# Step 14 of a pipelined body: the expert choice behind the tile, the softmax product between choice and weights, Tanh between the halves, stores later

### What does this kernel compute?

```python
h = _L0_tok_ref(x, L0_tok_w)                         # weighted sum of pairs of tokens
h = h + attention(_layernorm(h), ...)                # 12 heads, 187 tokens
h = h + ffn(_layernorm(h), ...)

# attention: q, k, v and the scores are rounded to 8 bits; then
x_int = jnp.maximum(x_int - max(x_int), n * x0_int)
q = jnp.floor(x_int / x0_int)
r = x_int - x0_int * q
z = r * (r + b_int) + c_int
exp_int = jnp.maximum(jnp.floor(z * jnp.exp2(n - q)), 0.0)   # the "product"
exp_sum = jnp.sum(exp_int, axis=-1, keepdims=True)            # the "sum"
ratio = jnp.round(exp_sum / jnp.maximum(exp_int, 1.0))
...                                                           # rounded to powers of two
# ffn
g = t @ gate_w.T + gate_b
vals, idx = jax.lax.top_k(g, 4)                               # the "choice"
w = jax.nn.softmax(vals, axis=-1) / 4                         # the "weights"
h = _swiglu(jnp.einsum('th,ehf->tef', t, w1) + b1)
y = jnp.einsum('tei,eih->teh', h, w2) + b2
out = jnp.einsum('teh,te->th', y, full_w) * 4
```

### What was edited?

- DVE, step 14: before, the order was choice, expert tile, one rounding, weights, softmax product and sum. Now it is tile, rounding, choice, product, weights, sum. The product has become a function of its own, with the same operations.
- ACT, step 14: Tanh, which lies between choice and weights, is issued ahead of the two activations of the tile's second half (L782, L784), behind its Gelu (L704).
- DVE, step 18: the output of the block before is added ahead of the step's tile and no longer behind it.
- SP: the stores of that output are issued 4 steps later.

```diff
--- before.py
+++ after.py
@@ -491,7 +491,7 @@
                     d, f = ffn_at(k, t)
                     if runs(d):
                         load_w(d, f)
-                    if f == Y_LAG and runs(d - 1):
+                    if f == 2 * Y_LAG and runs(d - 1):
                         store(d - 1)
                     if t == 5:
                         if runs(k + 2):
@@ -774,6 +774,9 @@
                             S.copy(wT32[cp][:], B_M[0:EXPERTS, 0:COLS]).then_inc(c_wT.sem, 1)
                             S.activation(wTs[cp][:], B_M[0:EXPERTS, 0:COLS], ACT.Copy, scale=-1.0 / WSCALE
                                          ).then_inc(c_wT.sem, 1)
+                    if t == 14 and runs(k - 1):
+                        sc.wait_ge(*c_dve.at(k - 1, C_D))
+                        S.activation(gt[:], gd[:], ACT.Tanh, scale=0.5).then_inc(c_tanh.sem, 1)
                     if runs(d):
 
 
@@ -783,10 +786,6 @@
                         sc.wait_ge(*d_v.at(d, f))
                         S.activation(lin[f % LRING][:], lin[f % LRING][:], ACT.Relu, scale=-1.0, bias=roof[:]
                                      ).then_inc(d_cap.sem, 1)
-
-                    if t == 14 and runs(k - 1):
-                        sc.wait_ge(*c_dve.at(k - 1, C_D))
-                        S.activation(gt[:], gd[:], ACT.Tanh, scale=0.5).then_inc(c_tanh.sem, 1)
 
                     if t % 8 in SHIFT_STEPS:
                         for b, g in front_at(k, t):
@@ -1145,12 +1144,18 @@
                 V.tensor_tensor(xq[:], sc16[:], xq[:], ALU.add).then_inc(sem, 1)
 
 
-            def softmax_sum(b, g):
+            def softmax_exp(b, g):
 
                 f = NB * g
                 sem = b_back.sem
                 ve.wait_ge(*b_sq.at(b, g))
                 V.scalar_tensor_tensor(ee[:], ee[:], cc(CP), q1[:].bitcast(bf16), ALU.add, ALU.mult).then_inc(sem, 1)
+
+
+            def softmax_sum(b, g):
+
+                f = NB * g
+                sem = b_back.sem
                 ve.wait_ge(*b_back.at(b, f + B_E))
                 V.tensor_reduce(rsum[:], ee[:], AX.X, ALU.add).then_inc(sem, 1)
                 ve.wait_ge(*b_back.at(b, f + B_SUM))
@@ -1286,14 +1291,12 @@
 
             def body(k, par):
                 for t in range(STEPS):
-                    if t == 14 and runs(k - 1):
-                        c_top(k - 1)
+                    d, f = ffn_at(k, t)
+                    if f == Y_LAG and runs(d - 1):
+                        block_out(d - 1)
                     d, f = ffn_at(k, t - TILE_LAG)
                     if runs(d):
                         tile(d, f)
-                    d, f = ffn_at(k, t)
-                    if f == Y_LAG and runs(d - 1):
-                        block_out(d - 1)
                     if t == 5 and runs(k + 1):
                         stage_a_pool(k + 1, (par + 1) % 2, (par + 1) % 2)
                     if t == 8 and runs(k + 1):
@@ -1309,12 +1312,17 @@
                     if t in (2, 10) and runs(k - 1):
                         attention_out(k - 1, 1 + t // 10)
                     if t == 14 and runs(k - 1):
-                        c_weights(k - 1)
+                        c_top(k - 1)
                     for part, when, at in ((softmax_max, 0, front_at), (softmax_power, 2, back_at),
-                                           (softmax_quotient, 4, front_at), (softmax_sum, 6, front_at)):
+                                           (softmax_quotient, 4, front_at), (softmax_exp, 6, front_at)):
                         if t % 8 == when:
                             for b, g in at(k, t):
                                 part(b, g)
+                    if t == 14 and runs(k - 1):
+                        c_weights(k - 1)
+                    if t % 8 == 6:
+                        for b, g in front_at(k, t):
+                            softmax_sum(b, g)
                     if runs(k - 1):
                         if t == 10:
                             c_residual(k - 1)
```

### Where does the old version spend its time?

How to read it: one execution, slowest core, us unless ns; L and a number is a source line. 1 busy time by engine, 2 the same in 40 slices (tenths; PEclk the granted TensorE clock), 3 DMA queues, 4 the chain that set the end, 5 groups by cost and what they waited for, 6 DMA issues and landing times.

```text
span 589.1 us, 7825 instructions; the slowest of 8 cores (581.7 to 589.1 us)
## 1 busy us (share of the span) xinstructions
PE 426.6 (72%) x2460; PEld 282.6 (48%) x2460; DVE 446.6 (76%) x726; ACT 394.9 (67%) x764; POOL 185.8 (32%) x189
## 2 busy tenths in 40 slices
PE   1349243438431779999759899986889995879996
PEld 1124111114220446666436566754667774657775
DVE  5745998897998688998977989899699836443442
ACT  1038565768552879999647999984788874536662
POOL 1270793957575340305040303244030404000000
PEclk9985555555655679999879899997989998889999
DMA  4610631111200052211000332210034350044210
GB/s 133 135 42 2 200 104 56 54 54 55 92 1 0 0 104 67 59 44 42 13 1 15 94 89 53 55 42 0 3 88 109 65 83 1 3 95 127 77 46 20
DMA packets 24693, 34.22 MB, mean 58 GB/s; under 512 B 5770, under 2 KB 22090, under 8 KB 24522
## 3 DMA queue, kind: packets, MB, share of 16 engines
q1 hardware_dynamic: 23596, 33.46, 22.3%
q10 hardware_dynamic: 1056, 0.26, 0.2%
HBM read 32.42 MB, written 1.28 MB: 57 GB/s over the span
## 4 chain that ended last, share of the span: by engine, by line
DVE 35%; PE 35%; ACT 14%; issue 9%; DMA 4%; POOL 1%; SPq 0%; ACTq 0%; DVEq 0%
PE bank L614 17%; PE bank L643 10%; DVE ee L1153 4%; DVE rsum L1155 4%; DVE q L1010 4%; DVE pat L1173 3%; DVE pf L1010 2%; ACT ai L797 2%; DVE th L1010 2%; ACT ee L811 2%; ACT pt L833 2%; ACT ai L825 2%; ACT lring L782 2%; ACT ee L805 1%; DVE xq L1010 1%
## 5 line engine op out<-in xcount | busy, mean ns | idle before, releaser
L643 PE MATMUL bank<-w,uring 128*128 128x192 f32 x576 | 115.0, 339 | 0.0
L643 PEld LDWEIGHTS bank<-w,uring 128*128 128x128 f32 x576 | 101.7, 200 | 7.5 <-issue 1.9
L927 POOL TENSOR_SCALAR ee<-ee,rs 128x187 f32<-128x187 f32 x96 | 60.0, 643 | 142.1 <-DVE rs L1159 142.0
L614 PE MATMUL bank<-tT,w1h 128*128 128x384 f16 x384 | 99.3, 342 | 3.3 <-ACT ai L825 2.5
L614 PE MATMUL bank<-tT,w1l 128*128 128x384 f16 x384 | 98.0, 338 | 0.0
L1276 DVE SCALAR_TENSOR_TENSOR uring<-lring,uring 128x384 f32<-128x384 f32 x96 | 55.1, 574 | 29.3 <-ACT lring L784 21.3
L782 ACT ACTIVATE lring<-bank,lift 128x384 f32<-128x384 f32 x96 | 55.6, 580 | 26.8 <-PE bank L614 23.4
L614 PE MATMUL bank<-tT,w1hR 128*128 128x384 f16 x192 | 65.2, 339 | 0.0
L704 ACT ACTIVATE uring<-bank 128x384 f32<-128x384 f32 x96 | 46.4, 483 | 24.7 <-PE bank L614 24.7
L784 ACT ACTIVATE lring<-lring,roof 128x384 f32<-128x384 f32 x96 | 59.3, 617 | 3.1
L797 ACT ACTIVATE ai<-ai,nmax 128x187 f16<-128x187 f16 x144 | 51.8, 443 | 4.7 <-DVE nmax L1010 4.7
(11 more groups left out here) (181 smaller groups left out, 811.4 us busy)
## 6 DMA issues: line engine op xcount, KB each, us to landing
lring<-w_rows SPq DMA_DIRECT2D x96, 96.0 KB, 3.4
wring<-w_rows SPq DMA_DIRECT2D x96, 96.0 KB, 3.1
lring<-in_w SPq DMA_DIRECT2D x4, 768.0 KB, 4.8
uring<-in_w SPq DMA_DIRECT2D x4, 768.0 KB, 4.8
w<-in_w SPq DMA_DIRECT2D x1, 2304.0 KB, 10.1
x<-in_x SPq DMA_DIRECT2D x8, 192.0 KB
ee<-in_wqk SPq DMA_DIRECT2D x1, 960.0 KB, 7.7
out<-res SPq DMA_DIRECT2D x8, 96.0 KB
```

The source lines that it names most:

```text
L614: last = mm(ps[:, 0:COLS], w[:, col:col + 128], T[:, j, :], start=n == 0, stop=n == 4)
L643: last = mm(o, slot_cols(u[t3 % RING][:, :], s), w2[:, t3, :], start=False, stop=t3 == TILES - 1, skip_group_check=True)
L927: last = G.tensor_scalar(ee[:, i, :], ee[:, i, :], rs4[:, i:i + 1], 1.0, ALU.mult, ALU.mult)
```

### How long did it take before?

| | |
|---|---|
| time, median of 3 runs | 590.9 us (589.91 to 593.44) |
| profiled execution | 590.87 us |
| its span, slowest of 8 cores | 589.1 us (581.7 to 589.1) |
| busy: PE, DVE, ACT, POOL | 426.6, 446.6, 394.9, 185.8 us |
| chain that ended last: DVE, PE, ACT, issue, DMA | 35%, 35%, 14%, 9%, 4% |
| of it DVE ee L1153, DVE rsum L1155 | 4%, 4% |
| DVE idle until Tanh (L789) ended | 14.1 us in 4 waits |
| PE busy, 309 to 316 us and 414 to 421 us | 7.00 of 7.00 us, both |
| PE busy, 316 to 327 us and 421 to 432 us | 7.72 and 7.25 of 11.00 us |
| PE busy, 432 to 485 us | 52.97 of 53.00 us |

### What did the forecast say?

Three engines were taken as nearly full, with the last-ending chain through step 14. Gains of 5.4 (middle bodies), 3 (first) and 2.4 us (last) made about 11 us; 8 us were kept, giving 583 us, between 578.5 and 589.

### Did it help?

The edit saved 0.82% of the run time.

The changed kernel took 586.56 us (median of 5 runs, 585.66 to 587.95) against 590.9 us (median of 5 runs, 589.72 to 593.45). The ratio is 0.9918, with an interval of 0.9896 to 0.994: 0.8% or 4.3 us faster. The profiled execution took 587.95 us; its slowest core, 5, spans 586.1 us.

The account below looks back on a forecast made before the run.

Parts of the forecast that it names:

- faster by over 1%: Whole kernel: the case that the change makes it faster by over 1%, chance 0.64.
- the sum of 11 us: Whole kernel: gains of 5.4, 3 and 2.4 us added up, of which 8 us were kept.
- a few tenths: SP's later stores: they take issues out of the way of weight loads, a few tenths of a us.
- 2.7 us off the chain: Step 14, two middle bodies: the product fills DVE's idle time before Tanh ends, softmax sum starts 2.7 us sooner, 5.4 us together.
- 3 us in the first: First body with a choice: idle time of the same kind and no tiles to wait for, 3 us gained.
- PE is busy only 7.25 of 11 us behind that wait, so there is room: PE behind the wait in front of the weights: busy 7.25 of 11 us, so it has room for the gain.
- The 3 us that were taken off the sum for PE: PE then runs without a gap for 53 us, so some gain ends as waiting: about 11 us cut to 8.
- Tanh ahead of two activations: Last body, no softmax: Tanh moves ahead of two activations, 1.2 us, ahead of weights through DRAM to tiles PE waits for.
- The output ahead of its tile: Last body: adding the block's output ahead of a tile of 1.2 us frees PE that much sooner.
- The strongest way to the other side: Step 14: ACT waits in Tanh, PE waits for the bank, 1 to 2 us lost in each of four bodies, 595 us.
- slower by over 1%: Whole kernel: the case that the change makes it slower by over 1%, chance 0.04.

### Why was the prediction right and where it was not?

**The main cause.** The change took out the wait that it aimed at: DVE's idle time in front of the expert weights, until Tanh ended, fell from 14.1 us to 1.3 us. But product and sum of the softmax had been covering the time that the weights take through DRAM to the next block's tiles, 6.2 to 8.2 us from their transposition to the first tile. With the product ahead of the weights DVE waits for those transfers: 11.6 to 14.9 us in the first three bodies with a choice, against 1.3 to 3.0 us before, and the softmax behind these three bodies comes no sooner (0.3 us later). With the weights' way through DRAM taken out of both kernels (tiles scaled by rows of an input) the changed one took 572.4 us and the one before 584.5 us, 12 us apart in place of 4.3. And the last output of the old block stands behind that wait on DVE, with PE waiting for it. What made the full change a gain, 0.8%, is the output's new place and the later stores: Tanh and DVE's order without them were 0.4% slower than the kernel before, with them 0.8% faster.

**Where the 4 us were gained.** The end came 4.0 us sooner (means over the 8 cores, set to the fourth softmax product). Of this 1.5 us were there when PE began to add up the last block's output, and 2.5 us came behind it, where PE has hardly a gap: the granted clock in its first 12 us there was 0.76 before and 0.97 after. Ahead of that place PE had idled 1.76 us for the weights' transposition and 1.3 to 2.6 us for the block's output in the kernel before; in the changed one both are nearly gone.

**The total, 583 us (578.5 to 589), faster by over 1% at 0.64.** Measured 586.56 us, within the range, in its slower part. The direction was right; the likeliest case, over 1%, did not come: it is 0.8%. That the total fell into the range is partly luck. Of the sum of 11 us, 8.4 were for the product in three bodies, and that move, made alone, lost 4 us. The gain came from Tanh, output and stores, for which the sum had 2.4 us and "a few tenths": they made up that loss and left 4.3 us, in part by PE's clock, which the sum had nowhere.

**The step that failed: "2.7 us off the chain" in each middle body and 3 us in the first, by the product in Tanh's idle time.** As a local reading it was right. In the changed kernel the product filled the idle time and the sum followed the weights at once. Wrong was that the next thing down the chain would move with it: the way of the weights through DRAM was counted for the last body alone. DVE's order alone, with Tanh, output and stores as before, gave a ratio of 1.0074, so this step gave not 8.4 us less but, by itself, about 4 us more. What it ran into was a new wait, for the weights from DRAM, 2.4 to 5.5 us a body in that kernel and 2.4 to 7.4 us in the full change, and one of PE for the block's output, 7.7 to 9.8 us in all with DVE's order alone against 2.2 to 5.3 before.

**"PE is busy only 7.25 of 11 us behind that wait, so there is room."** There was room on PE, but the room was never what decided. PE's own order has the next block's bias product (its first matmuls on the new output) behind the old block's output, and that came from DVE. The 3 us that were taken off the sum for PE were taken off for the wrong reason: without the way through DRAM the change was worth 12 us on the same PE.

**Tanh ahead of two activations, 1.2 us in the last body.** The move was right in kind. With Tanh alone moved the kernel took 590.2 us against 593.4, a ratio of 0.9971 whose interval reaches over 1. Its own 1.2 us in the last body is seen on PE, which no longer idles 1.76 us ahead of the weights' transposition (0.2 us in the changed kernel). In the first body it could not help the tiles: the weights were ready 2.3 us sooner, but their transposition on PE stood behind a projection and its evacuation on ACT, and the transfer to DRAM began as late as before (51.3 us behind the fourth product on average, in both). A timeline of PE in the changed kernel shows it, at the first body:

```profile
203.16 0.49 PE L591 MATMUL bank<-id,gw 128*16 128x128 f32 x3 [0.85 <-ACT qf L739]
```

The weights of that body had been finished at 200.3 us.

**The output ahead of its tile, 1.2 us once, and the stores "a few tenths".** This term was too small. Alone, the two gave 2.2 us (ratio 0.9963), by PE's wait for the output falling from 2.2 to 5.3 us to at most 0.8 us. On top of the new order they gave 7 us (0.9918 against 1.0038): PE's first matmuls of the new block come 2.1, 4.4 and 5.5 us sooner, in the two middle bodies and the last, than without them. Which of the two, the place of the output or the later stores, gives how much was not tried. The trace shows that with the early stores SP held two loads of weights behind them, and DVE waited 4.7 us for one of them (into the buffer wring) in the last body; with the later stores that wait is gone, but PE ran without a gap there in the kernel before, so it may have cost nothing.

**The strongest way to the other side: ACT held in Tanh, 595 us.** It did not happen: on the slowest core ACT never stood idle ahead of Tanh, and DVE waited for Tanh once, 1.3 us in the last body. Nor did the case "slower by over 1%" come with a part of the change: DVE's order alone was 0.7% slower, and Tanh with DVE's order 0.4% (596.6 us against 592.8), by the wait for the weights and not by Tanh.

### What carries over to other kernels?

When work is moved into an idle time, ask what it was covering at its old place: here 5 us of vector work lay over a trip of 6.2 to 8.2 us through DRAM, and once half of it had moved, DVE waited 2.4 to 4.6 us for the trip in each middle body. A wait on a long-latency path is only shortened by starting the path sooner or by putting independent work behind its start, not by filling the wait in front of it. And when an in-order engine gains a new wait, move what others wait for, such as the last output of the old block, ahead of it: that was worth 2 us by itself and 7 us beside the new wait.

### What did the runs show of the hardware?

- A wait of 3.1 to 3.2 us on PE cost more than its length. In the traces the six output matmuls behind it took 2.29 us in place of 1.14, and pairs of the expert products 0.82 to 0.85 us in place of 0.49, for about 7 us; the mean granted clock of an 8 us window there fell from 0.97 to 0.72 over the cores. Shorter waits can cost as much: in the last body of the kernel before, PE idled 1.76 us and some 12 us later 1.3 to 2.6 us, and the clock of the 12 us behind was 0.76 (mean of 8 cores). But in the second middle body of the kernel with Tanh alone moved, PE idled 1.5 to 2.3 us for the block's output and the clock stayed at 0.98. So a wait moved to PE can be dearer than its time says; which wait is, these runs do not settle.
- The weights' transfer to DRAM, 24 KB, took 1.5 us from issue to the next instruction that waited for it. The Trainium skill, "DMA: Bandwidth & Descriptors", "Anatomy of one DMA — SWDGE (gpsimd) path", states about 2.0 us of fixed cost for a transfer issued by GpSimd. This one was issued by SP, and the trace has the shorter 1.51 us; no transfer issued by GpSimd was run to compare.
- From the issue of the first load of weights to the tile that used it took 3.3 to 5.3 us over cores and bodies after the change, with the same 96 KB loads. Why it differs so between cores was not looked into.
- With loads from rows of an input in place of the small buffer, two cores of one run spent 44 and 52 us waiting for such loads where the other six spent 4 to 7 us, and spanned 590 and 594 us against 578 to 582. The median time from issue to landing of the two groups of loads was 8.6 and 9.7 us on the slower of the two cores, against 3.0 us for both on the slowest core of the changed kernel with the same rows. What caused it was not tried.
